# Weight blocks beside the chunk changes cast from DRAM to DRAM in stage three, dequantizations spread over the attention, and a third blended tile

## The diff under test

Three parts. The blocks of 14 units (the first two and last two of every chunk, but not the last two of the last chunk) are cast from DRAM to DRAM by 56 copies issued on GpSimd's queue during stage three, two in each pair of units from pair 6 on, and their later load copies 16-bit data. The dequantizations of unit 0 move from steps 116 to 119 of the attention to steps 35, 51, 67 and 83, that of unit 1's first block from step 122 to 99, and the sums beside them move with it. The blended tile `ac` has three buffers instead of two; small tiles are packed to make room, and one difference of unit 1 lies in another slot, so that four waits change.

```diff
--- before.py
+++ after.py
@@ -180,7 +180,7 @@
     if u == 0:
         return {1: 0, 2: 1, 4: 2, 6: 3}[k]
     if u == 1:
-        return {1: 8, 2: 10, 4: 6, 6: 11}[k]
+        return {1: 8, 2: 10, 4: 9, 6: 11}[k]
     return TRING[(2 * {1: 0, 2: 1, 4: 2, 6: 3}[k] + u % 2) % 4]
 
 
@@ -206,6 +206,14 @@
 LOADS += [("b", u, jb) for jb in (B22, B21) for u in (2, 3)]
 LOADS += [("b", 2 * d + i, jb) for d in range(2, NU // 2)
           for jb in range(4) for i in range(2)]
+CAST = [NU3 + c * NV + i for c in range(len(CHUNK)) for i in (0, 1, 14, 15)
+        if (c, i) not in ((3, 14), (3, 15))]
+CASTS = [(u, jb) for u in CAST for jb in range(4)]
+CAST_D0 = 6
 
 
 def load_slot(key):
@@ -250,6 +258,10 @@
     t_y = nc.dram_tensor("y", [32, 128, TOWN], F32,
                          kind="ExternalOutput").ap()
     t_xa = nc.dram_tensor("xa", [32, 128, TOWN], F32, kind="Internal").ap()
+    t_ci = nc.dram_tensor("ci", [len(CAST), 4, 128, 2048], I16,
+                          kind="Internal").ap()
+    t_cf = nc.dram_tensor("cf", [len(CAST), 4, 128, 2048], F16,
+                          kind="Internal").ap()
     t_lv = [nc.dram_tensor(f"lv{c}", [7, 128, n * 512], F16,
                            kind="Internal").ap()
             for c, n in enumerate(CHUNK)]
@@ -288,7 +300,6 @@
     cosq, sinq = c1[:, 0:TOWN], c1[:, TOWN:2 * TOWN]
     blend = c1[:, 2 * TOWN:2 * TOWN + 32].bitcast(F32)
     A_MID = o
-    ident = sb("ident_sb", [128, 128], F16, o); o += 256
     krt = sb("krt", [128, THALO], BF16, o); o += 3072
     vaug = sb("vaug", [128, 12 * VW], BF16, o); o += 3136
     A_QR = o
@@ -297,23 +308,24 @@
     A_RT = o
     rt1 = sb("rt1", [128, 512], F32, o); o += 2048
     rt2 = sb("rt2", [128, 512], F32, o); o += 2048
-    dd = [sb(f"dd{i}", [128, 4], F32, o + 32 * i) for i in range(2)]; o += 64
-    rc = [sb(f"rc{i}", [128, 4], F32, o + 32 * i) for i in range(2)]; o += 64
-    ww = [sb(f"ww{i}", [128, 4], F32, o + 32 * i) for i in range(2)]; o += 64
-    w12 = [sb(f"w12{i}", [128, 2], F32, o + 32 * i) for i in range(2)]
-    o += 64
+    ident = sb("ident_sb", [128, 128], F16, o)
+    small = sb("small", [128, 32], F32, o); o += 128
+    dd, rc, ww, w12 = ([small[:, 8 * j + 4 * i:8 * j + 4 * i + w]
+                        for i in range(2)]
+                       for j, w in enumerate((4, 4, 4, 2)))
     A_CT = o
     ct = [sb(f"ct{i}", [128, 128], F32, o + 512 * i) for i in range(2)]
     o += 1024
-    ac = [sb(f"ac{i}", [128, 256], F16, o + 512 * i) for i in range(2)]
-    o += 1024
+    ac = [sb(f"ac{i}", [128, 256], F16, o + 512 * i) for i in range(3)]
+    o += 1536
     A_PT = o
     pt = [sb(f"pt{i}", [128, 6144], BF16, o + 12288 * i) for i in range(2)]
     o += 24576
     su16 = [sb("su160", [128, 512], F16, o),
             sb("su161", [128, 512], F16, A_PT + 2048)]
     o += 1024
-    assert o <= 229344
+    assert o <= 229368
 
     p = A_PT
     xnth = [sb("xnth0", [128, NJ * 256], F16, p),
@@ -396,6 +408,7 @@
         s_y, s_ls = sem("s_y"), sem("s_ls")
         s_l1, s_l2, s_h1, s_h2 = (
             sem("s_l1"), sem("s_l2"), sem("s_h1"), sem("s_h2"))
+        s_cast = sem("s_cast")
         s_lt = [sem("s_lt0"), sem("s_lt1")]
         s_lf = [[sem(f"s_lf{k}_{i}") for i in range(2)] for k in range(7)]
         s_r = [[sem(f"s_r{i}_{q}") for q in range(4)] for i in range(2)]
@@ -471,7 +484,7 @@
                     g.wait_ge(*produced(1, 3))
                     g.wait_ge(s_t[4], 2)
                 elif key[1:] == (2, B21):
-                    g.wait_ge(*produced(1, 4))
+                    g.wait_ge(s_aos, 16 * 16)
                 elif key[1:] == (3, B21):
                     g.wait_ge(*produced(1, 5))
                     g.wait_ge(s_t[6], 2)
@@ -489,6 +502,26 @@
                         g.wait_ge(*produced(u - 2, 5))
                         g.wait_ge(s_t[6], u - 1)
 
+            def down_source(u, jb):
+                return t_dn[chunk_of(u)][column_unit(u), jb]
+            def cast_place(u, jb):
+                t_c = t_ci if quantized(u) else t_cf
+                return t_c[CAST.index(u), jb][:, 0:npairs(u) * 128]
+            def down_block(u, jb):
+                if u not in CAST:
+                    return down_source(u, jb)
+                if (u, jb) == CASTS[0]:
+                    g.wait_ge(s_cast, 16 * len(CASTS))
+                return cast_place(u, jb)
+            def cast(i):
+                if 0 <= i < len(CASTS):
+                    u, jb = CASTS[i]
+                    g.dma_start(cast_place(u, jb), down_source(u, jb)
+                                ).then_inc(s_cast, 16)
             for key in LOADS:
                 place_free(key)
                 sl = load_slot(key)
@@ -501,12 +534,14 @@
                 elif stage3(key[1]):
                     src = t_gu[key[1] // 2, key[1] % 2, key[2]]
                 else:
-                    u = key[1]
-                    src = t_dn[chunk_of(u)][column_unit(u), key[2]]
+                    src = down_block(key[1], key[2])
                 dst = wr[sl][:, 0:src.shape[-1]]
                 if key[0] == "b" and quantized(key[1]):
                     dst = dst.bitcast(I16)
                 g.dma_start(dst, src).then_inc(s_w[sl], 16)
+                if key[0] == "b" and stage3(key[1]) and (
+                        key[1] % 2 and key[2] in (B11, B22)):
+                    cast(2 * (key[1] // 2 - CAST_D0) + key[2] // 2)
 
 
         def sync_program(sy):
@@ -565,12 +600,12 @@
                 sy.dma_start_transpose(
                     ath[h % 3][:, b * 256:b * 256 + 256].rearrange(
                         "p (q t) -> p q t", t=128),
-                    ac[b % 2][:, :]).then_inc(s_at[b], 16)
+                    ac[n % 3][:, :]).then_inc(s_at[b], 16)
                 if b == 1 and h >= 2 and h % 2 == 0:
                     heads_out(h // 2 - 1)
                 if b == 2 and h >= 2 and h % 2 == 0:
                     head_sums_out(h // 2 - 1)
-                if n == 60:
+                if n == 24:
                     sy.dma_start(suraw0[:, :], t_su[0]).then_inc(s_raw0, 16)
                 if n == 124:
                     sy.wait_ge(s_av, 124)
@@ -1117,17 +1152,12 @@
                     v.wait_ge(*{1: (s_qw, 31), 2: (s_q[1], 31),
                                 4: (s_qw, 32), 6: (s_q[1], 32)}[k])
                 elif u == 1:
-                    if k == 4:
-                        v.wait_ge(s_aos, 16 * 16)
-                    else:
+                    if k != 4:
                         v.wait_ge(*produced(0, {1: 0, 2: 3, 6: 5}[k]))
                         v.wait_ge(s_t[{1: 1, 2: 4, 6: 6}[k]], 1)
                 elif u < 4 and k in (1, 2):
-                    if (u, k) == (3, 1):
-                        v.wait_ge(s_t[4], 2)
-                    else:
-                        v.wait_ge(*produced(
-                            1, {(2, 1): 1, (2, 2): 2, (3, 2): 6}[(u, k)]))
+                    v.wait_ge(*produced(1, {(2, 1): 1, (3, 1): 4,
+                                            (2, 2): 2, (3, 2): 6}[(u, k)]))
                 elif k in (1, 2):
                     v.wait_ge(*produced(u - 2, {1: 4, 2: 6}[k]))
                 else:
@@ -1238,28 +1268,27 @@
 
                 if 8 <= n < 20:
                     x_sum(n - 8)
-                if 116 <= n < 120:
-                    dequant(0, n - 116)
-                if n == 118:
+                if n in (35, 51, 67, 83):
+                    dequant(0, (n - 35) // 16)
+                if n == 99:
+                    dequant(1, B11)
+                if n == 116:
                     t_sum(0, 1)
+                if n == 117:
+                    t_sum(0, 2)
                 if n == 119:
-                    t_sum(0, 2)
+                    t_sum(0, 4)
                 if n == 120:
-                    t_sum(0, 4)
-                if n == 121:
                     t_sum(0, 6)
-                if n in (120, 121):
-                    x_sum(2 * n - 228)
-                    x_sum(2 * n - 227)
+                if 119 <= n < 123:
+                    x_sum(n - 107)
                 if n == 122:
-                    dequant(1, B11)
+                    dequant(1, B12)
                 if n == 123:
-                    dequant(1, B12)
+                    t_sum(1, 1)
                 if n == 125:
-                    t_sum(1, 1)
+                    dequant(1, B22)
                 if n == 126:
-                    dequant(1, B22)
-                if n == 127:
                     t_sum(1, 2)
                 h, b = n // 4, n % 4
                 if b == 1 and h >= 2 and h % 2 == 0:
@@ -1347,11 +1376,11 @@
                         ct[qi][:, :], ALU.mult, ALU.add)
                 ins.then_inc(s_mix, 1)
                 v.wait_ge(s_mix, n + 1)
-                if n >= 2:
-                    v.wait_ge(s_at[(n - 2) % 4], 16 * ((n - 2) // 4 + 1))
+                if n >= 3:
+                    v.wait_ge(s_at[(n - 3) % 4], 16 * ((n - 3) // 4 + 1))
```

(4 more changed lines are left out.)

## The computation

```python
xn = _layernorm(x, axis=-1)
x = x + _L0_attn_ref(xn, Wq, Wk, Wv, Wo) + _L0_ffn_ref(xn, gate_q, gate_s, up_q, up_s, down_q, down_s)

# attention: windows of 512 every 256 tokens, one K/V head for 32 Q heads
scores = jnp.einsum('bhqd,bkd->bhqk', Qw, Kw) * scale
attn = jax.nn.sigmoid(scores)
attn = attn / jnp.sum(attn, axis=-1, keepdims=True)
wout = jnp.einsum('bhqk,bkd->bhqd', attn, Vw)
blended = (1.0 - alpha) * out[:, :, i:oe] + alpha * wout[:, :, :oe - i]
...
return out @ Wo.T

# MLP: H, I = 4096, 11008; W = (q - 8) * s, one scale for 128 rows
g = jnp.einsum('bsh,hi->bsi', x, Wg)
u = jnp.einsum('bsh,hi->bsi', x, Wu)
return jnp.einsum('bsi,ih->bsh', jax.nn.silu(g) * u, Wd)
```

## The kernel as it stood

| what | value |
|---|---|
| time, median of 3 | 4415.11 us (4409.56 to 4457.58) |
| time of the profiled execution | 4423.36 us |
| span of the profiled core (core 2, the slowest) | 4421.8 us |
| spans of all cores | 4385.2 to 4421.8 us |
| TensorE busy | 4253.6 us, 96% |
| VectorE busy | 3043.3 us, 69% |
| ScalarE busy | 757.5 us, 17% |
| GpSimd busy | 354.4 us, 8% |
| HBM read, written | 842.18 MB, 114.95 MB |
| chain that ended last | PE 85%, DMA 7%, DVE 3%, issue 3% |

### One profiled run, no edit

The page is one execution under the profiler, slowest core; times in us unless marked ns, Lnnn a source line. Parts: engine busy times, 40 slices in busy tenths (PEclk is TensorE's granted clock), DMA queues, the critical chain, the costliest instruction groups (busy, mean ns, idle before and its releaser), DMA issues.

```text
span 4421.8 us, 62503 instructions; the slowest of 8 cores (4385.2 to 4421.8 us)
## 1 busy us (share of the span) xinstructions
PE 4253.6 (96%) x21168; PEld 2000.2 (45%) x21232; DVE 3043.3 (69%) x4092; ACT 757.5 (17%) x1142; POOL 354.4 (8%) x672
## 2 busy tenths in 40 slices
PE   5999999799999999999999999989999999999999
PEld 4545555344444444444444444434434444443444
DVE  6587777777777777777777777768633457776675
ACT  5433333111111111111111111111000000100000
POOL 0000000000000000000000000011100000000000
PEclk8999999999999999999999999999999999998899
DMA  9445543565555565555556555699998898889785
GB/s 274 70 87 94 85 93 77 101 116 108 115 111 108 114 119 109 108 115 111 107 115 119 109 108 116 127 242 232 241 221 172 174 248 191 185 188 229 153 174 136
DMA packets 274775, 629.89 MB, mean 142 GB/s; under 512 B 59040, under 2 KB 111904, under 8 KB 266528
## 3 DMA queue, kind: packets, MB, share of 16 engines
q0 software_dynamic: 96192, 339.78, 46.5%
q1 hardware_dynamic: 177840, 285.27, 20.6%
q10 hardware_dynamic: 432, 0.83, 0.1%
HBM read 842.18 MB, written 114.95 MB: 216 GB/s over the span
## 4 chain that ended last, share of the span: by engine, by line
PE 85%; DMA 7%; DVE 3%; issue 3%; SPq 1%; ACT 0%; another core or an unknown queue 0%; DVEq 0%; POOL 0%; ACTq 0%; POOLq 0%
PE ps L880 75%; PE ps L762 7%; DMA g<-lv 3%; PE ps L811 2%; PE ps L788 1%; DMA xst<-xs 1%; DMA wr<-wqt 1%; DMA lv<-lt 1%; DMA ath<-ac 1%; SPq L595 1%; DVE ac L1353 1%; DVE ct L1345 1%; PE ps L721 0%; PE ps L710 0%; DVE rt L1006 0%
## 5 line engine op out<-in xcount | busy, mean ns | idle before, releaser
L880 PE MATMUL ps<-g,wr 128*128 128x512 f16 x16240 | 3556.3, 383 | 70.5 <-DMA g<-lv 38.3
L880 PEld LDWEIGHTS ps<-g,wr 128*128 128x128 f16 x16240 | 1598.6, 99 | 2025.2 <-issue 195.8
L1157 DVE TENSOR_TENSOR wr<-wr,wr 128x2048 f16<-128x2048 f16 (+1 forms) x600 | 705.0, 1186 | 531.2 <-PE ps L880 528.9
L1100 DVE SCALAR_TENSOR_TENSOR wr<-wr,su 128x2048 f16<-128x2048 int16 x344 | 778.8, 2284 | 3.5 <-DMA wr<-gut 3.3
L762 PE MATMUL ps<-g,wr 128*128 128x512 f16 x2048 | 465.2, 380 | 1.0 <-DMA wr<-wqt 1.0
L1100 DVE SCALAR_TENSOR_TENSOR wr<-wr,sd 128x1024 f16<-128x1024 int16 (+1 forms) x320 | 402.0, 1299 | 54.2 <-DMA wr<-dnt 48.9
L509 POOL DMA_DIRECT2D wr<-gut x344 | 182.4, 531 | 1933.4 <-PE ps L880 1523.8
L762 PEld LDWEIGHTS ps<-g,wr 128*128 128x128 f16 x2048 | 200.8, 98 | 230.8 <-issue 5.5
L1504 ACT ACTIVATE c11g<-ps 128x512 f32<-128x512 f32 x75 | 44.9, 598 | 1244.3 <-PE ps L880 1244.3
L509 POOL DMA_DIRECT2D wr<-dnt x256 | 135.7, 530 | 1388.0 <-PE ps L880 1159.6
L1488 ACT ACTIVATE pt<-ps 128x1536 bf16<-128x1536 f32 x128 | 185.7, 1451 | 8.7 <-PE ps L788 8.7
(11 more groups left out here) (81 smaller groups left out, 1626.5 us busy)
## 6 DMA issues: line engine op xcount, KB each, us to landing
wr<-gut POOLq DMA_DIRECT2D x344, 512.0 KB, 6.5
wr<-dnt POOLq DMA_DIRECT2D x192, 512.0 KB, 8.8
g<-lv SPq DMA_DIRECT2D x49, 1024.0 KB, 36.5
xa<-rt SPq DMA_DIRECT2D x168, 256.0 KB, 7.0
rt<-xa SPq DMA_DIRECT2D x168, 256.0 KB, 6.6
lv<-lt SPq DMA_DIRECT2D x43, 896.0 KB, 4.7
wr<-wqt POOLq DMA_DIRECT2D x64, 512.0 KB, 6.0
xst<-xs SPq DMA_DIRECT2D x11, 2048.0 KB, 18.7
```

Source lines behind the costliest of these rows:

```text
L880: ins = t.matmul(ubank(u, b), w[:, m * 128:(m + 1) * 128], leaf[k][:, m * 512:(m + 1) * 512], start=(m == 0 and k in (0, 1, 5)), stop=(m = ...
L1100: ins = v.scalar_tensor_tensor(w3.rearrange("p (a c) -> p a c", c=128), w3.bitcast(I16).rearrange("p (a c) -> p a c", c=128), -8.0, s2.uns ...
L1157: v.tensor_tensor(out, a, b, ALU.subtract).then_inc(s_t[k], 1)
```

## Timing with the edit

Run time went down by 1.1%.

The changed kernel took 0.9885 times as long as the kernel before, 95% interval 0.9849 to 0.9922: about 51 us off 4415, so 4364 us. The dies of one kernel lie up to 20 to 25 us apart (4339.6 to 4360.2 and 4382.1 to 4404.6 us), so a difference of two or three microseconds between two such medians says nothing.

The account below looks back on a forecast made before the run. The prediction held that TensorE bounds the kernel nearly everywhere, idling only at the attention's end and where the leaves change. Its terms, 25 + 5 + 12 + 11 = 53 us off 4415, gave 4362 us, range 4328 to 4402.

Parts of the forecast that it names:

- The waits for leaf loads: At the three chunk changes, TensorE's waits for leaf loads on full DMA engines: 25 of 38.3 us go.
- The step that failed: At each chunk change, both pairs of units beside it ask 12 us less of full DMA engines, together 24 us.
- the forecast's own price of 12 us a pair: Beside a chunk change, eight blocks a pair, about 3.2 us each with the cast and 1.7 us without.
- The waits of TensorE for VectorE's combination at the start of the chunks: After 2700 us TensorE waits 15.0 us for one combination; 5 us of that go.
- The clock: Where the leaves change, the granted clock falls as well as TensorE waiting; some 12 us of low clock go.
- 80 us at 0.81 behind the last change: Behind the last chunk change, low clock without waits: 307 matmuls where stage three's pace fits 371, some 14 us.
- The end of the attention: Four dequantizations of 2.28 us leave busy VectorE there, a fifth the stretch behind; with the third blended tile, net 11 us less.
- The strongest way to end slower: In stage three, casts hold the weight loads' queue: 56 delays of 1.5 us make 84 us, about 4445 us.
- the 180 us of engine time that the forecast gave them: In stage three the 56 casts cost about 180 us of DMA time, but with engines little over half busy: nothing.

## Afterwards

### Why the prediction was right, and where it was not

Measured was a ratio of 0.9885 (0.9849 to 0.9922), about 51 us less; 53 us were forecast. The main cause of the gain is that the weight blocks of the first pair of units of each chunk reach the core as 16-bit data, so that the leaf loads (the activations that a chunk's units share, loaded anew at each chunk change), which share the DMA engines with them, arrive in time. With only those 32 blocks cast early the dies at full clock took 4344.5 us, against 4389.9 us for the kernel before on the same chip, 45 us less; all 56 blocks cast early, without the change to the attention, took 4341.5 us, 48 us less. Three savings make up those 48 us: 28 us of waits for leaf loads, 6 us of waits for VectorE's combination, and some 14 us of TensorE's clock.

**The waits for leaf loads: 25 us were forecast to go, 28.0 went.** They fell from 37.7 to 9.7 us a core, and from 38.3 to 10.3 between the two slowest cores. The mechanism was the one forecast, time on shared, full DMA engines: a leaf load landed in a median of 36.5 us before and of 21.9 us after, although nothing of it was changed; only the loads on GpSimd's queue became lighter. The Trainium skill, "DMA: Bandwidth & Descriptors", section "Issuing engines are not separate DMA queues", says that DMAs of all issuing engines run on the same 16 DMA engines and interleave. The trace agrees: loads on SyncE's queue landed 15 us sooner when loads on GpSimd's queue shrank. Whether the halved source bytes or the missing cast made them lighter was not separated.

**The step that failed was to count both pairs of units around a chunk change alike, as 24 us of DMA time together.** Nearly all of the gain comes from the pair behind a change. With the last pair of each chunk alone cast early, the ratio was 0.9996 (0.9965 to 1.0026), the leaf waits stayed at 37.9 us a core and the leaf loads landed after 36 to 40 us; with the first pair alone the waits fell to 11.6 us, and the loads landed after 21 to 24 us. Weights are loaded one pair ahead, so the last of the last pair's blocks was issued 13 us before the first leaf load, while the next chunk's were issued around and between them. At the forecast's own price of 12 us a pair, the first pairs give back 36 us at three changes, enough for the 28 us of waits, so the wrong count did no harm to the sum. What the other 24 casts bring is small: 4 us less by dies with them alone (4385.7 against 4389.9 us), and 2.7 us between the first pairs alone and the whole change, which the scatter of the dies hides.

**The waits of TensorE for VectorE's combination at the start of the chunks: 5 us forecast, 5.7 measured** (13.4 to 7.7 us a core). They too hang on the first pair's blocks: 8.0 us with only those cast early, 14.7 with only the last pair's. Behind what is left stands, on core 3, another queue: the last leaves of stage three take 25.5 us to be stored to DRAM, issued on SyncE's queue behind the new leaf loads (26.4 us before), and the input rows that VectorE's combination waits for are fetched only after that.

**The clock: 12 us forecast, 12.6 on core 7, 14 over all cores.** On core 7 the three changes gave back 205 matmuls, 44.2 us, of which 31.6 us were waits and 12.6 us granted clock (0.95 to 0.99 in the 200 us around the first change). Over all cores, TensorE's busy time behind 2800 us beyond 0.2155 us a matmul has a median of 21.2 us before and 7.5 after. It went with the stops: 9.2 us with only the first pairs cast early, where most of the waiting was gone, and 21.0 us with only the last pairs, where it was not. The forecast, however, leaned on 80 us at 0.81 behind the last change, and only cores 2 and 3 showed that, in one execution. That the clock falls with the stops was right; that the size came out was in part luck.

**The end of the attention: 11 us forecast, next to nothing found.** The five dequantizations of stage three's first weights do leave the crowded end of the attention, and by 2800 us TensorE is ahead, by 6 us without the casts and by 3 us with them (the median of cores 0 to 3 had done 9226 matmuls, with the casts alone 9212). With this part alone, however, the kernel took 4393.1 us against 4393.6 for the kernel before on the same chip, so 11 us are ruled out. The casts without it took 4341.5 us and with it 4341.8, a comparison in which two or three microseconds would not show. Without the casts, 3.4 of the 6 us were found again as longer waits at the chunk changes, which the DMA engines paced.

**The strongest way to end slower, casts that make stage three's weights land late, did happen in its first half.** VectorE waited 64.4 us for those weights on the slowest core instead of 3.3, and hardly any of that comes from the attention part, which alone left these waits at 2.3 us or less on every core from 900 to 2800 us. The second half, TensorE waiting, did not happen: it was busy 1900.00 of 1900.00 us in stage three, and the 56 casts with their result unread, together with the attention part, left the time at 4389.0 us against 4389.9. VectorE was busy some 73% of stage three, and its idle time took up the lateness. Whether the casts took the 180 us of engine time that the forecast gave them is not settled: the DMA share of the median core over 900 to 2800 us rose from 0.59 to 0.70 with the casts alone, 209 us, and to 0.765 with the whole change, 332 us, but it was already 0.65 with the attention part alone, which makes no casts.

### What to carry to other kernels

Where a phase change floods the DMA engines, list the transfers by the time of their issue, not by the work they belong to: in this kernel those in flight beside the flood were worth making lighter and the others hardly, and with prefetching they belong to the phase behind the change. Byte width can be moved from such a place into a stage where the engines have room and the weights have slack, even though more bytes are moved in total. A head start before a stretch that another resource paces can be lost in that stretch, so measure it alone.

### What the runs showed of the hardware that was not expected

- The DMA share is no fixed price of a set of transfers. From 900 to 2800 us, with the same copies in flight, it was 0.58 to 0.65 on the cores of one execution and 0.59 to 0.70 on those of another; with the casts it differed by up to 0.12 between the cores of one execution. The price of a single DRAM-to-DRAM cast can't be read from it: by the median core it comes out at 1.7 us (casts alone against attention alone), 3.7 (against the kernel before) or 5.9 (whole change against the kernel before), where a load with the cast takes 3.2.
- What the change is worth hangs on the chip. Where even the calmer dies ran at 0.95 to 0.96, the casts alone gave 15.4 us instead of 48.4, and the kernel with the attention part alone had 15.9 us of leaf waits a core instead of 39.1. That a slower TensorE asks for its leaves later would explain it, but was not tested by itself.
- A stop of TensorE costs more than its own length: around the first change core 7 of the kernel before was busy 177.22 us for 792 matmuls, which at full pace are 170.7 us, so 22.8 us of waiting went with 6.5 us of clock.
